# A graph network's second layer: TensorE's register loads every 22 steps instead of every 20, and half as many counts

**Trace summary.** The page is one execution under the profiler, slowest core; times in us unless marked ns, Lnnn a source line. Parts: engine busy times, 40 slices in busy tenths (PEclk is TensorE's granted clock), DMA queues, the critical chain, the costliest instruction groups (busy, mean ns, idle before and its releaser), DMA issues. The chain is left out here.

```text
span 1324.8 us, 22076 instructions
## 1 busy us (share of the span) xinstructions
PE 1164.4 (88%) x5128; PEld 871.5 (66%) x5128; DVE 1071.3 (81%) x2597; ACT 893.1 (67%) x2609; POOL 811.5 (61%) x855
## 2 busy tenths in 40 slices
PE   5888789999999999999998776899999999999996
PEld 3444567777777777777774454577777777777773
DVE  5555589999999999999997894777777777677776
ACT  2121389989989998998995474567666676667650
POOL 3000777777777777777760002777777777777773
PEclk8999799999999999999999887899999999999998
DMA  7112777777777777777773003333333333333334
GB/s 192 49 51 91 213 212 216 211 215 212 215 212 213 213 213 211 213 208 216 215 203 121 0 24 100 92 108 110 108 110 111 110 111 106 108 110 108 111 114 147
DMA packets 78855, 195.60 MB, mean 148 GB/s; under 512 B 15687, under 2 KB 34668, under 8 KB 78734
## 3 DMA queue, kind: packets, MB, share of 16 engines
q0 software_dynamic: 53952, 169.45, 45.4%
q1 hardware_dynamic: 21272, 21.56, 5.4%
q10 hardware_dynamic: 3510, 3.20, 0.7%
HBM read 180.91 MB, written 13.24 MB: 147 GB/s over the span
## 5 line engine op out<-in xcount | busy, mean ns | idle before, releaser
L691 POOL DMA_INDIRECT ring<-qv_tab,v_src x440 | 427.6, 972 | 247.0 <-POOLq L230 113.2
L1363 POOL DMA_INDIRECT y_ring<-y_tab,e_idx x380 | 373.0, 982 | 243.3 <-POOLq L1085 127.8
L752 ACT ACTIVATE ring<-ring 128x65 f32<-128x65 f32 x1720 | 431.6, 336 | 0.0
L1515 DVE SCALAR_TENSOR_TENSOR kx<-bank,rdeg,kx 128x256 f32 x440 | 212.4, 483 | 121.0 <-PE bank L1464 110.5
L1445 PE MATMUL bank<-y_parts,src_hot 128*128 128x512 f32 x900 | 271.1, 431 | 11.1 <-DVE y_ring L1493 10.2
L800 PE MATMUL bank<-kx,hotT 128*128 x880 | 238.1, 395 | 43.1 <-ACT hotT L709 43.1
L1464 PE MATMUL bank<-y_ring,hot 128*128 x880 | 239.8, 395 | 33.8 <-SPq L1386 18.5
L814 PE MATMUL bank<-ring,hot 128*128 128x265 f32 x880 | 259.8, 394 | 2.7 <-DVE acc L989 2.4
L1397 ACT ACTIVATE src_hot<-src_off,piece_id 128x640 fp32r<-128x640 f32 x180 | 149.5, 831 | 141.7 <-PE bank L1445 95.9
L800 PEld LDWEIGHTS bank<-kx,hotT 128*128 128x128 f32 x880 | 162.3, 193 | 99.8 <-issue 79.1
L1464 PEld LDWEIGHTS bank<-y_ring,hot 128*128 128x128 f32 x880 | 164.6, 193 | 80.6 <-issue 50.9
(11 more groups left out here) (254 smaller groups left out, 924.9 us busy)
## 6 DMA issues: line engine op xcount, KB each, us to landing
ring<-qv_tab,v_src POOLq DMA_INDIRECT x440, 3.8
qv_tab<-qv_out SPq DMA_DIRECT2D x25, 264.0 KB, 2.1
y_ring<-y_tab,e_idx POOLq DMA_INDIRECT x380, 2.8
y_tab<-acc SPq DMA_DIRECT2D x12, 256.0 KB, 2.3
out_dram<-kx ACTq DMA_DIRECT2D x24, 128.0 KB
xs<-in_x_dram SPq DMA_DIRECT2D x4, 640.0 KB, 13.0
kx<-in_x_dram SPq DMA_DIRECT2D x4, 640.0 KB
src_i<-in_src_dram SPq DMA_DIRECT2D x36, 64.0 KB, 2.9
```

What stands on the lines that cost most here:

```text
L691: pool.indirect_dma_start(one_step(r, 0, PITCH), None, qv_tab, bass.IndirectOffsetOnAxis(ap=v_src[:, r:r + 1], axis=0)).then_inc(got[r % R ...
L752: A.activation(part, part, ACT.Copy, scale=one_step(r, EX + h, EX + h + 1)).then_inc(scaled, 1)
L1363: pool.indirect_dma_start(y_ring[:, e % RH, :], None, y_tab, bass.IndirectOffsetOnAxis(ap=e_idx[:, e:e + 1], axis=0)).then_inc(y_got[e % R ...
L1515: V.scalar_tensor_tensor(row, bank[r % SB][:, 0:D], rdeg[:, bass.ds(tiles[r % U], 1)], row, ALU.mult, ALU.add).then_inc(sums_added, 1)
```

**Timings so far.**

| | before |
|---|---|
| time, median of 3 | 1328.88 us (1328.46 to 1330.39) |
| profiled execution, its own time | 1326.71 us |
| its span | 1324.8 us |
| PE busy | 1164.4 us (88%) |
| DVE busy | 1071.3 us (81%) |
| ACT busy | 893.1 us (67%) |
| POOL busy | 811.5 us (61%) |

**Task.**

```python
h = jnp.maximum(_layernorm(x, axis=-1), 0.0)
x = x + _L0_gnn_ref(h, src, dst, ...)          # attention over edges
h = jnp.maximum(_layernorm(x, axis=-1), 0.0)
# _L1_gnn_ref(h, edge_weight1, W, b, src, dst):
msg = feat[src] * eweight
agg = jax.ops.segment_sum(msg, dst, num_segments=n)
deg = jax.ops.segment_sum(jnp.ones((src.shape[0],), dtype=feat.dtype), dst, num_segments=n)
h_neigh = agg / jnp.maximum(deg, 1.0)[:, None]
h = jnp.concatenate([h_neigh, feat], axis=-1)
x = x + (h @ W.T + b)
```

**Change tried.** TensorE loads the places of 22 steps at once, not of 20, and of the counts only the 11 that the even steps use. The block boundaries are steps 0, 22, 44, ..., 418, twenty of them where there were twenty-two. Each of steps 22 to 396 among them follows one of the picking's pieces (`LOADED in piece_at`); a piece of picking stood directly ahead of some of the old boundaries as well.

```diff
-    LOADED = 20
+    LOADED = 22
...
-        assert RH % 2 == 0 and LEAD <= HR - 4 and STEPS % LOADED == 0 and RH > NT - 1 + 8
+        assert RH % 2 == 0 and LEAD <= HR - 4 and STEPS % LOADED == 0 and LOADED % 2 == 0 and LOADED in piece_at and 2 * LOADED in piece_at and RH > NT - 1 + 8
...
-                        _, counts = nc.values_load_multi_w_load_instructions(e_count[0:1, bass.ds(r, LOADED)], engines=[pe.engine],
+                        _, counts = nc.values_load_multi_w_load_instructions(e_count[0:1, r + 1:r + LOADED:2], engines=[pe.engine],
...
-                        pe.wait_ge(landed, counts[r % LOADED + 1] & 1023)
+                        pe.wait_ge(landed, counts[r % LOADED // 2] & 1023)
```

**Outcome.** The kernel now needs 7.1% more time.

| | before | after |
|---|---|---|
| time, median | 1328.26 us (1327.19 to 1330.57) | 1422.88 us (1420.62 to 1427.79) |
| ratio, 95% interval | | 1.0713 (1.0698 to 1.0728) |
| profiled execution, its own time | 1326.71 us | 1429.57 us |
| its span | 1324.8 us | 1427.6 us |
| PE busy | 1164.4 us (88%) | 1201.9 us (84%) |

A forecast was written before the change was run, and what follows sets the result against it. TensorE was taken to set the second layer's pace; a 3.3 us gain less 0.5 to 1 us, tail near neutral, was said to leave some 2.5 to 3 us: 1326.2 us, 1322.0 to 1329.6 in 8 of 10 cases.

The forecast's parts named there:

- the pair of loads: TensorE's two register loads per boundary, second layer: estimated at 2.4 to 2.7 us after the change instead of 2.72.
- The strongest way to a slower kernel: TensorE's load time is fixed: fourteen 0.94 us gaps (13.2) plus serial tail loads, near 1331.5 us; slower overall given 0.09.
- the one old boundary directly behind a third piece: Step 220 on TensorE, gap 0.94 us, taken as the model for the new boundaries, with gaps of 0.6 to 0.9.
- four boundaries: Four of 18 new TensorE loads at steps 22 to 396, an own product just ahead: taken as hidden, fourteen remain.
- 12.7 us down to 9.4: TensorE's gaps, steps 40 to 400: twelve totalling 12.7 us become fourteen of about 0.67, 9.4 us; gain 3.3 us.
- The tail: Last boundary, 4.36 us gap moving from step 420 to 418: near neutral, one stall less deep, one more in series.
- VectorE's own load: In the tail it follows TensorE's load instead of running beside it; in the rival this adds 2 us or more.
- The 0.5 to 1 us that the prediction gave back before first pieces: VectorE still loads tiles at multiples of 20, no longer in the shadow of TensorE's gap: costs 0.5 to 1 us.

**Why the prediction was wrong.**

**What sets the time of a register load.** The prediction put the pair of loads at 2.4 to 2.7 us after the change, by counting values: two more places, half the counts. This is the step that failed. The load of 11 counts, every second value, took 2.63 us and that of 22 places 1.85 or 5.2 us in turn, so the pair took 4.5 or 7.8 us. The main cause of the 95 us is the form of these two sources: with both fetched as 24 neighbouring values from a start that is a multiple of four, and the blocks kept where the change put them, the loads took 1.62 us each and the kernel 1340.58 us, 82.3 us less than the change's 1422.88 us. Of this, mending the places' load alone gave back 46.2 us (every second block of 22 starts two values off a multiple of four), and mending the counts as well gave another 36.1 us. Each form slows the old kernel by itself: with every second count loaded, and nothing else changed, it took 1348.58 us, and with its places loaded as 22 values from two values early, 1437.18 us in one execution, against 1329.67 us. The counts' load has both a stride of two and an odd start, and which of the two makes it dear was not tried.

All loads of the second layer on TensorE and VectorE had 20 neighbouring 4-byte values from a multiple of four, and the prediction took their 1.36 us as a price that more or fewer values would scale. One load of another form did stand in the trace of before, ScalarE's 24 neighbouring two-byte values from the start of `tile_end`:

```profile
L1414 ACTq TENSOR_LOAD <-tile_end x1: 5288/5288/5288, 1284.1 to 1284.1; - x1
```

That is 0.22 us a value, against 0.07 us in the other rows. Eleven values at 0.22 us make 2.4 us, close to the 2.63 us measured. So the row would have given the price of the slow form, though not which forms are slow, and the range ought to have been open upwards. Why this load is slow (its type, its engine, or the table's place) was not tried.

The Trainium skill, in "Runtime: NRT & Kernel Launch", section Instruction fetch mechanics, puts a register load at about 200 ns a register, even in bulk, speaking of the runtime's loads from HBM. The single values here, read from SBUF at 0.24 us, are near it; neighbours from a multiple of four took 0.07 us a value, and for them the measurement decides.

**The rival that was named.** The strongest way to a slower kernel was said to be a fixed cost of the load, 0.94 us gaps and 1331.5 us. The direction was right and the mechanism wrong: the cost wasn't fixed, it hung on the form, with 11 counts at 2.63 us where 20 had taken 1.36, and 22 places at 1.85 or 5.2 us.

**How much of a pair hides behind a piece.** Read from the one old boundary directly behind a third piece (0.94 us of a 2.72 us pair shown), this held in every kernel: 6.06 and 2.70 us after the change, 2.46 and 2.48 us with the places mended, 1.45 to 1.62 us with both mended (less at step 44, where an own product follows at once: 2.42, 2.19 and 1.15 us). About 1.78 us hides and all above it is lost. The prediction took four boundaries, those with an own product just ahead, as hidden. With both loads mended they showed 0.20 to 0.23 us of a pair of 3.24 us, so about 3 us hides there and the step was sound for the pair it assumed; with the change's pairs they showed 1.45 to 4.81 us.

**Where the blocks stand.** The prediction expected the new boundaries to save idle time, 12.7 us down to 9.4. With both loads mended, at 3.24 us a pair, TensorE's idle time before the matmuls of the second layer was 55.1 us against 45.5 of before, and the kernel took 10.9 us more. Were the pair the 2.72 us of before, fourteen boundaries with nothing but a piece ahead would show 0.94 us each, 13.2 us. The 12.7 us left out the gap of 1.28 us at step 20, though the new side counted step 22; with it the old side is 14.0 us. So standing behind picking is worth under 1 us in itself, since the sequencer starts only 0.7 us ahead of the piece, while at old boundaries with more queued the pair had been hidden whole. This sum is worked out and not run. Two more of the prediction's own sums don't come out: 3.3 less 0.5 to 1 is 2.3 to 2.8 us, not 2.5 to 3, and a gap of 0.67 us lies near the low end of its 0.6 to 0.9. Both are small beside the loss.

**The clock.** The prediction had no term for it. Each gap of 6 us was followed by some 4 to 6 us of granted clock 0.50 (1.2 GHz): the first four matmuls behind the gap at step 66 took 2.07 us instead of 1.13. Over the second layer the same matmuls were busy 32.8 us longer (576.3 against 543.5), a third of the loss, beside 67.1 us more idle time. With the gaps cut to about 1.5 us, busy time was back at 542.1 us.

**The tail.** It was called near neutral. The last pair's gap grew from 4.36 to 10.16 us, since its places, two values off a multiple of four, took 8.09 us there. VectorE's own load, which the prediction feared in series, did follow TensorE's, but took 1.35 us and left VectorE idle for 0.93 us and TensorE for 0.56 us, not the 2 us or more that the rival gave it. The 0.5 to 1 us that the prediction gave back before first pieces has its like in TensorE's idle time ahead of the picking, 11.9 us after the change against 11.1; what caused that was not tried.

**What to carry to other kernels.**

Price an instruction by rows of its own form: when a change alters the stride or the start of a small operand, the duration of the old form bounds nothing, and the range must say so. Look for the same instruction on other engines too: here one row held the slow price. For register loads of 4-byte values from a table, fetch neighbouring values from a start that is a multiple of four values and a multiple of four of them, even if half go unused; if only every second value is needed, 24 fetched were quicker than 11 picked out. After a change, look at min, median and max of an instruction that ought to take one time; a spread there names the culprit sooner than the chain of waits, which calls a sequencer's load "issue".

**What the runs showed of the hardware.**

Register load times on TensorE's sequencer, outside the tail:

| values (4 bytes each) | start | us | us each |
|---|---|---|---|
| 20 neighbours | multiple of four | 1.36 | 0.068 |
| 24 neighbours | multiple of four | 1.62 | 0.068 |
| 22 neighbours | multiple of four | 1.85 | 0.084 |
| 22 neighbours | two off | 5.2 | 0.237 |
| 11, every second | odd | 2.63 | 0.239 |
| 10, every second | odd | 2.40 | 0.240 |

Two more values past 20 cost 0.49 us and two more again give 0.23 us back. Fours at 0.27 us and single values at 0.24 us give all six: 5 x 0.27 + 2 x 0.24 = 1.83 for the third, 22 x 0.24 = 5.28 for the fourth. That the chip fetches fours is read from these times. For neighbours the runs tried starts of zero and two values off a multiple of four, not one or three, and every second value was only tried from an odd start. The starts are counted within the table. ScalarE's one load, of 24 neighbouring two-byte values, took 5.2 to 5.3 us in all six kernels, 0.22 us each, so the fours are shown for the 4-byte tables alone.

Near the end of the kernel, where the output is being written, some of the same loads are slower: 8.09 us for 5.2, 2.97 for 1.62, 2.40 for 1.36. Others there are not: with the places two values early the last one took 5.21 us. What slows them was not tried.

The clock does not fall after every gap of like size. Before the change a gap of 1.85 us (step 260) was followed by it and one of 1.93 us (step 40) was not; with the places mended, ten of fourteen gaps of 2.19 to 2.65 us were; with both mended, none of the eighteen at steps 22 to 396, all of 1.62 us or less, was.
